# Other places in the unit for tiles, step products, routing pieces and scatters in a fused Mamba and mixture-of-experts kernel

## What was changed

No operation's shape changes. The step products 4 and 5 of each unit go from ScalarE to VectorE (`BY_SCALAR`). ScalarE's factors are issued 2 items ahead instead of 3, the loads of C are issued 6 items ahead instead of 12, and tiles, step products, the pieces of softplus, norm and routing, the scatters and some transfers stand at other items. In the steady units `e` goes from item 59 to 53 and `pf` from 55 to 57, so that the short TensorE products stand farther from each other.

```diff
--- before.py
+++ after.py
@@ -62,7 +62,7 @@
 HCS = 8
 CS = 6
 
-BY_SCALAR = (1, 3, 4, 5, 6)
+BY_SCALAR = (1, 3, 6)
 HALVES = (slice(0, HALF_ROWS), slice(HALF_ROWS, P))
 
 
@@ -328,39 +328,39 @@
         OWN = ["d2", "d3", "T2", "T3", "r0", "r1", "r2", "r3", "z0", "z1", "z2", "z3"]
         FIRST_OF = ("c0", "c2", "d0", "d2", "r0", "r2")
         ROUTING = ["o0", "o1", "t0", "t1", "lg", "pf"]
-        PLACE = [("x2", 0), ("T2", 1), ("d2", 2), ("d3", 2), ("c0", 6), ("c1", 6), ("x1", 8), ("x0", 9), ("T3", 11), ("z3", 11),
-                 ("o0", 11), ("o1", 14), ("z2", 19), ("z0", 20), ("z1", 20), ("r0", 22), ("r1", 22), ("c2", 26), ("c3", 26),
-                 ("low", 35), ("x3", 36), ("t0", 36), ("r2", 41), ("r3", 41), ("t1", 43), ("d0", 44), ("d1", 44), ("bc", 47),
-                 ("lg", 47), ("X2", 50), ("X0", 52), ("T0", 52), ("pf", 55), ("T1", 55), ("e", 59), ("X3", 59), ("X1", 61)]
-        A_AT = [m + -3 for m in range(ITEMS)]
+        PLACE = [("T2", 0), ("d2", 2), ("d3", 2), ("x2", 2), ("c0", 3), ("c1", 3), ("T3", 9), ("x1", 10), ("o0", 11), ("z3", 13),
+                 ("o1", 14), ("z1", 17), ("z0", 17), ("z2", 19), ("r0", 22), ("r1", 22), ("c2", 26), ("c3", 26), ("x0", 34),
+                 ("low", 35), ("t0", 35), ("x3", 39), ("r2", 41), ("r3", 41), ("t1", 43), ("d0", 44), ("d1", 44), ("bc", 46),
+                 ("lg", 47), ("T0", 48), ("X2", 51), ("X1", 52), ("e", 53), ("pf", 57), ("X3", 59), ("X0", 60), ("T1", 60)]
+        A_AT = [m + -2 for m in range(ITEMS)]
         FILL_AT = [2 * f + (-2, -3)[f % 2] for f in range(FILLS)]
         JOIN_AT = [2 * f + 0 for f in range(FILLS)]
         SUM_AT = [4 * (n // 2) + (7, 7)[n % 2] for n in range(2 * QUADS)]
-        STEPS_AT = [52, 52, 60, 61, 61, 75, 80, 85]
-        SCATTER_AT = (3, 7, 8, 9, 12, 13, 15, 19)
-        ADD_RELU_AT = (59, 60, 25, 26)
-        EXP_AT = (49, 15)
-        SUMS_AT = (17, 20)
-        SILU_AT = 35
-        LN_AT = (50, 18)
-        ENDS_AT, BOTH_AT = 60, 48
-        MAX_AT, INDEX_AT, IDS_AT, CHOOSE_AT, CANDIDATES_AT, REDUCE_AT, PLACES_AT, NOTED_AT = 53, 54, 54, 55, 57, 59, 60, 62
-        ROOT_AT, NORMALISE_AT = 27, 29
-        X_T_AT, HALO_IN_AT, HALO_OUT_AT = 42, 0, 40
+        STEPS_AT = [52, 52, 60, 61, 61, 76, 81, 81]
+        SCATTER_AT = (5, 7, 8, 9, 12, 13, 17, 20)
+        ADD_RELU_AT = (55, 59, 17, 28)
+        EXP_AT = (53, 3)
+        SUMS_AT = (16, 18)
+        SILU_AT = 36
+        LN_AT = (53, 18)
+        ENDS_AT, BOTH_AT = 61, 45
+        MAX_AT, INDEX_AT, IDS_AT, CHOOSE_AT, CANDIDATES_AT, REDUCE_AT, PLACES_AT, NOTED_AT = 53, 55, 55, 56, 58, 61, 61, 63
+        ROOT_AT, NORMALISE_AT = 23, 24
+        X_T_AT, HALO_IN_AT, HALO_OUT_AT = 27, 1, 42
         SKIP_AT = (25, 24, 43, 42)
-        SKIP_ADD_AT = (31, 44)
-        GATED_AT = (37, 36, 5, 6)
-        TOKENS_AT, ROWS_OUT_AT, BC_OUT_AT, PARTS_AT = 28, 41, 32, 40
-        C_AT = [4 * (n // 2) + n % 2 + -12 for n in range(2 * QUADS)]
+        SKIP_ADD_AT = (32, 44)
+        GATED_AT = (37, 38, 5, 4)
+        TOKENS_AT, ROWS_OUT_AT, BC_OUT_AT, PARTS_AT = 23, 39, 31, 42
+        C_AT = [4 * (n // 2) + n % 2 + -6 for n in range(2 * QUADS)]
         CARRY_AT = [4 * q + 5 for q in range(QUADS)]
-        LATER_BY = {'T0': 2, 'T3': 1, 'X2': 1, 'X3': 1, 'bc': 2, 'c0': 1, 'c1': 1, 'c2': 2, 'd0': 2, 'd1': 3, 'd2': 3, 'd3': 2, 'e': 1, 'lg': 1, 'low': 1, 'o0': 3, 'o1': 2, 'r0': 3, 'r1': 3, 'r2': 1, 'r3': 1, 't0': 2, 'x1': 1, 'x2': 1, 'x3': 4, 'z0': 2, 'z1': 2, 'z2': 1, 'z3': 4}
...
-        STEPS_FIRST = [38, 58, 61, 68, 74, 77, 85, 85]
-        SILU_FIRST, SKIP_ROWS_AT, TURN_AT, FILL_FIRST = (24, 29), 26, 14, 55
-        EXP_FIRST, LN_FIRST, ENDS_FIRST, BOTH_FIRST = 44, 52, 62, 28
+        LATER_BY = {'T0': 3, 'T1': 2, 'T2': 1, 'T3': 4, 'X0': 1, 'X1': 1, 'X2': 1, 'X3': 1, 'bc': 1, 'c0': 1, 'c1': 1, 'c2': 4, 'd0': 1, 'd1': 2, 'e': 1, 'lg': 2, 'o0': 3, 'o1': 4, 'pf': 1, 'r0': 4, 'r1': 4, 'r3': 4, 't0': 2, 'x2': 1, 'x3': 4, 'z1': 2, 'z3': 1}
...
+        STEPS_FIRST = [42, 39, 61, 55, 71, 77, 83, 83]
+        SILU_FIRST, SKIP_ROWS_AT, TURN_AT, FILL_FIRST = (25, 29), 56, 14, 62
+        EXP_FIRST, LN_FIRST, ENDS_FIRST, BOTH_FIRST = 43, 43, 63, 33
         ORDER, ORDER_FIRST, ORDER_SECOND = ({t: n for n, (t, _) in enumerate(places)} for places in (PLACE, PLACE_FIRST, PLACE_SECOND))
         INNER = len(PLACE)
```

More of the change, by code:

```diff
@@ L357, in mamba @@
-        PLACE_FIRST = [('x1', 3), ('x3', 7), ('x0', 7), ('x2', 9), ('c0', 15), ('c1', 15), ('c2', 19), ('c3', 19), ('low', 25), ('T0', 30), ('bc', 30), ('d0', 31), ('d1', 31), ('e', 34), ('T1', 38), ('X1', 40), ('X0', 50)]
-        PLACE_SECOND = [('T2', 1), ('c0', 1), ('c1', 1), ('d2', 6), ('d3', 6), ('z0', 12), ('Y2', 15), ('z3', 16), ('z1', 17), ('z2', 17), ('Y3', 18), ('T3', 21), ('r0', 22), ('r1', 22), ('c2', 26), ('c3', 26), ('low', 35), ('r2', 41), ('r3', 41), ('d0', 45), ('d1', 45), ('X2', 47), ('bc', 48), ('e', 51), ('X3', 52), ('T1', 56), ('X0', 56), ('T0', 58), ('X1', 60)]
@@ L359, in mamba @@
-        LATER_SECOND = {'T0': 1, 'T3': 1, 'X0': 3, 'X2': 3, 'Y3': 3, 'bc': 3, 'c2': 4, 'd0': 2, 'd1': 3, 'd3': 2, 'e': 2, 'lg': 5, 'low': 1, 'o1': 6, 'r0': 6, 'r1': 10, 'r2': 2, 'r3': 4, 't0': 4, 't1': 1, 'x0': 1, 'x1': 1, 'x2': 2, 'x3': 5, 'z0': 1, 'z2': 4}
-        LATER_FIRST = {'T0': 3, 'T1': 4, 'X0': 11, 'bc': 1, 'c2': 2, 'c3': 2, 'd0': 4, 'd1': 5, 'e': 2, 'low': 2, 'x0': 1, 'x1': 1, 'x2': 5}
-        STEPS_FIRST = [38, 58, 61, 68, 74, 77, 85, 85]
-        SILU_FIRST, SKIP_ROWS_AT, TURN_AT, FILL_FIRST = (24, 29), 26, 14, 55
@@ L363, in mamba @@
-        EXP_FIRST, LN_FIRST, ENDS_FIRST, BOTH_FIRST = 44, 52, 62, 28
+        LATER_BY = {'T0': 3, 'T1': 2, 'T2': 1, 'T3': 4, 'X0': 1, 'X1': 1, 'X2': 1, 'X3': 1, 'bc': 1, 'c0': 1, 'c1': 1, 'c2': 4, 'd0': 1, 'd1': 2, 'e': 1, 'lg': 2, 'o0': 3, 'o1': 4, 'pf': 1, 'r0': 4, 'r1': 4, 'r3': 4, 't0': 2, 'x2': 1, 'x3': 4, 'z1': 2, 'z3': 1}
+        PLACE_FIRST = [('x0', 1), ('x2', 2), ('x1', 8), ('x3', 8), ('c0', 16), ('c1', 16), ('c2', 22), ('c3', 22), ('low', 27), ('bc', 34), ('d0', 38), ('d1', 38), ('X0', 41), ('T1', 43), ('T0', 43), ('X1', 54), ('e', 56)]
@@ new lines, in mamba @@
+        PLACE_SECOND = [('d2', 0), ('d3', 0), ('T2', 0), ('z3', 1), ('c0', 3), ('c1', 3), ('z0', 9), ('Y2', 12), ('T3', 15), ('Y3', 18), ('z1', 19), ('r0', 22), ('r1', 22), ('z2', 23), ('c2', 27), ('c3', 27), ('low', 34), ('r2', 41), ('r3', 41), ('d0', 43), ('d1', 43), ('bc', 45), ('X2', 47), ('e', 48), ('X0', 52), ('X3', 55), ('T0', 57), ('T1', 59), ('X1', 61)]
+        LATER_SECOND = {'T0': 2, 'T1': 3, 'T2': 2, 'T3': 6, 'X2': 3, 'X3': 3, 'Y2': 4, 'Y3': 3, 'bc': 4, 'c0': 1, 'c1': 1, 'c2': 3, 'c3': 4, 'd0': 1, 'd1': 1, 'e': 1, 'lg': 5, 'low': 2, 'o1': 6, 'r0': 2, 'r1': 7, 'r2': 5, 'r3': 10, 't0': 4, 't1': 1, 'x0': 1, 'x1': 1, 'x2': 2, 'x3': 5, 'z0': 2, 'z1': 2, 'z2': 3, 'z3': 1}
@@ L364, in mamba @@
+        LATER_FIRST = {'T0': 8, 'T1': 3, 'X0': 8, 'X1': 3, 'bc': 2, 'c0': 3, 'c1': 4, 'c3': 2, 'd0': 3, 'd1': 4, 'e': 5, 'x0': 5, 'x1': 8, 'x2': 12, 'x3': 10}
+        STEPS_FIRST = [42, 39, 61, 55, 71, 77, 83, 83]
+        SILU_FIRST, SKIP_ROWS_AT, TURN_AT, FILL_FIRST = (25, 29), 56, 14, 62
+        EXP_FIRST, LN_FIRST, ENDS_FIRST, BOTH_FIRST = 43, 43, 63, 33
         ORDER, ORDER_FIRST, ORDER_SECOND = ({t: n for n, (t, _) in enumerate(places)} for places in (PLACE, PLACE_FIRST, PLACE_SECOND))
```

## The program it belongs to

```python
# Mamba layer
x_in, z = split(x @ in_proj_w.T + in_proj_b)
x_conv = silu(causal_conv4(x_in) + conv_b)
dt_low, Bm, Cm = split(x_conv @ x_proj_w.T)            # 64, 16, 16
dt = softplus(dt_low @ dt_proj_w.T + dt_proj_b)
def step(h, inp):                                       # over the 2048 positions
    A_bar = exp(dtt[..., None] * A)
    B_bar = (A_bar - 1.0) / safe_A * Bt[:, None, :]
    h = A_bar * h + B_bar * xt[..., None]
    y = einsum('bds,bs->bd', h, Ct) + D * xt
y = ys * silu(z)
x = layernorm(x + y @ out_proj_w.T + out_proj_b)
# mixture of experts
score = sigmoid(x @ gate_w + gate_b); best two, weights normalised to sum 1
x = layernorm(x + shared_mlp(x) + weighted sum of the two experts' mlp(x))
```

## The kernel as it stood

| | |
|---|---|
| time, median of 3 runs | 2211.55 us (2206.46 to 2212.96) |
| profiled execution, its own time | 2212.33 us |
| its span in the profile | 2210.4 us |
| granted TensorE clock, mean | 0.976 |
| busy: PE, DVE, ACT, POOL | 93%, 79%, 73%, 80% |
| Mamba units, about | the first 1760 us |
| one unit, about | 107 us |

### One profiled run, no edit

One profiled execution on the slowest core, in us unless ns is written; L12 is line 12 of the kernel. 1 busy time (PEld: TensorE's weight loads), 2 busy tenths in 40 slices (PEclk: granted clock), 3 DMA queues, 4 the chain that ended last, 5 costly groups with the idle time before them and its releaser, 6 DMA issues.

```text
span 2210.4 us, 68119 instructions
## 1 busy us (share of the span) xinstructions
PE 2056.2 (93%) x26550; PEld 1247.9 (56%) x26550; DVE 1741.9 (79%) x2900; ACT 1604.9 (73%) x3482; POOL 1776.1 (80%) x1696
## 2 busy tenths in 40 slices
PE   6999999999999999999999999999999888899996
PEld 3555555555555555555555555555555545788864
DVE  3898889898988888989898888898889894455456
ACT  5887778787878686868686868686868664466647
POOL 2897889888888989898989898989898983566554
PEclk9999999999999999999999999999999989999998
DMA  3232333333333333333233323232323353586568
GB/s 90 92 104 75 108 99 108 99 108 100 108 99 99 103 100 92 115 93 111 93 116 93 108 96 111 90 118 90 117 87 110 118 178 119 153 263 197 183 210 285
DMA packets 152700, 267.43 MB, mean 121 GB/s; under 512 B 26424, under 2 KB 65340, under 8 KB 151998
## 3 DMA queue, kind: packets, MB, share of 16 engines
q1 hardware_dynamic: 136878, 220.88, 32.5%
q0 software_dynamic: 14784, 42.16, 5.3%
q10 hardware_dynamic: 720, 0.05, 0.0%
HBM read 205.62 MB, written 57.39 MB: 119 GB/s over the span
## 4 chain that ended last, share of the span: by engine, by line
PE 50%; ACT 18%; DVE 14%; issue 10%; POOL 6%; DMA 1%; ACTq 0%; POOLq 0%; SPq 0%; another core or an unknown queue 0%; DVEq 0%
DVE h L1211 11%; PE g_ps L1003 9%; PE y_ps L964 9%; PE banks L1904 6%; ACT h L734 6%; POOL hc L656 5%; PE work L1055 4%; PE work L1052 3%; PE banks L1911 3%; PE work L1069 3%; PE work L1114 2%; PE banks L1954 2%; ACT b_steps L750 2%; PE banks L1893 2%; PE work L1025 1%
## 5 line engine op out<-in xcount | busy, mean ns | idle before, releaser
L656 POOL TENSOR_TENSOR hc<-h,c_rep 128x512 f32<-128x512 f32 x1024 | 1295.2, 1289 | 194.8 <-DVE h L1211 63.8
L1211 DVE TENSOR_TENSOR_SCAN h<-g_ps,carry,h 128x512 f32<-128x512 f32 x1024 | 1272.0, 1272 | 26.2 <-POOL y_gated L616 7.5
L734 ACT ACTIVATE h<-dt,a_mat 128x512 f32<-128x512 f32 x1024 | 696.5, 714 | 87.9 <-POOL hc L656 48.1
L1003 PEld LDWEIGHTS g_ps<-b_steps,x_conv_rows 64*64 64x64 f32 x16384 | 475.1, 134 | 271.5 <-issue 197.9
L1003 PE MATMUL g_ps<-b_steps,x_conv_rows 64*64 64x128 f32 x16384 | 545.5, 273 | 16.0 <-DVE h L1211 15.4
L964 PE MATMUL y_ps<-hc,dg_inv 64*64 64x512 f32 x2048 | 503.7, 609 | 2.8 <-DVE y_gated L1218 1.3
L965 PE MATMUL y_ps<-hc,dg_inv 64*64 64x512 f32 x2048 | 503.1, 609 | 0.0
L964 PEld LDWEIGHTS y_ps<-hc,dg_inv 64*64 64x64 f32 x2048 | 141.3, 137 | 234.7 <-issue 183.4
L1202 DVE TENSOR_TENSOR g_ps<-g_ps,minus_u 128x16 f32<-128x16 f32 x512 | 87.8, 171 | 196.0 <-PE g_ps L1003 195.1
L1694 POOL DMA_INDIRECT y_planes<-gathered,home x144 | 140.1, 973 | 124.1 <-DVE gathered L2133 100.4
L1904 PE MATMUL banks<-gathered,w_now 128*128 128x128 f32 x1152 | 158.2, 281 | 26.6 <-ACT w_now L1763 13.1
(11 more groups left out here) (273 smaller groups left out, 2636.9 us busy)
## 6 DMA issues: line engine op xcount, KB each, us to landing
c_rep<-bc_rows SPq DMA_DIRECT2D x512, 256.0 KB
gathered<-slot_rows SPq DMA_DIRECT2D x144, 129.5 KB
gathered<-y_planes SPq DMA_DIRECT2D x32, 512.0 KB, 7.5
w_up<-in_x_t SPq DMA_DIRECT2D x16, 512.0 KB, 6.1
x_raw<-in_x_tok SPq DMA_DIRECT2D x16, 512.0 KB, 4.9
out<-x_t SPq DMA_DIRECT2D x16, 512.0 KB, 3.1
x_t_rows<-y_gated SPq DMA_DIRECT2D x15, 512.0 KB, 5.1
x_t<-x_t_rows POOLq DMA_DIRECT2D x12, 512.0 KB
```

The lines of the kernel that those rows point to most:

```text
L656: nc.gpsimd.tensor_tensor(hc[:, at_all % HCS], h[:, at_all % SLOTS], c_rep[:, at % CS], ALU.mult).then_inc(hc_ready, 1)
L734: nc.scalar.activation(h[:, (ITEMS * u + m) % SLOTS], dt[:, c], ACT.Exp, scale=a_mat[:, c, s:s + 1]).then_inc(factor_ready, 1)
L1003: one = nc.tensor.matmul(g_ps[some, e, r * T + k * P:r * T + (k + 1) * P], x_rows[rows, c, k, some], steps_of, start=True, stop=True)
L1211: nc.vector.tensor_tensor_scan(slot, du, slot, carry[:, batch(u), c, s:s + 1], ALU.add, ALU.mult).then_inc(scanned, 1)
```

## Forecast, written ahead of the run

No engine alone was taken as the bound, but waits between in-order queues, TensorE nearest. 18 us won less 7 lost left 11, and new places 5: 2211.5 - 11 - 5, about 2196 us, range 2160 to 2228 us.

## On the chip

Slower: a run takes 0.74% more time than it did.

The change made the kernel 0.7% slower: 2226.44 us (median of 10 runs, 2223.96 to 2234.97) against 2210.86 us for the kernel before in the same runs, a ratio of 1.0074 with a 95% interval of 1.0061 to 1.0088. The profiled execution took 2228.04 us, with a span of 2226.2 us and a mean granted TensorE clock of 0.977.

The account below looks back on a forecast made before the run.

Parts of the forecast that it names:

- no engine alone is the bound: In the Mamba units TensorE comes nearest, 102.3 to 104.0 us busy of 107; waits between in-order queues lose the time.
- the term of 7 us lost: VectorE gains two step products a unit at 1.12 us, 36 us in all, costing about 7 us on the chain.
- the term of 18 us won: ScalarE loses 16 operations of 340 ns a unit, 87 us in all; two fifths of 44 us on the chain won.
- the term of 5 us won: New places empty the banks earlier, against scans with less reserve: about 5 us won, estimated by feel from TensorE's idle time.
- TensorE's own busy time would stay: On TensorE, busy time was to stay as it was, since its products are the same.
- The rival: VectorE's added products hit back-to-back scans, two items' reserve fails ScalarE's bursts: 36 us lost, 18 won, about 2230 us; slower 0.24.

## Review

### Why the prediction was wrong

**The outcome and its main cause.** The kernel was forecast to take 2196 us, 0.7% faster; it took 2226.44 us, 0.7% slower. The time lies within the range that was given (2160 to 2228 us), near its slow end; the direction was wrong. The cause is the new places of the loads and of the work that waits for them: C loaded 6 items ahead instead of 12, the store of the norm's rows ahead of the loads of the parts, GpSimd's product of the parts three items earlier. With these four numbers alone put back, the changed kernel took 2156.53 us, a ratio of 0.9752 to the kernel before, where the change has 1.0074. They cost 3.2% of the time, about 70 us, and hid a gain of 2.5%, about 55 us, of the rest of the change.

**The step that failed: queued loads without a term in the sum.** The prediction held that no engine alone is the bound, and that a unit loses time where one in-order queue holds back another. That was right. It did not look at the queue that decided, the DMA queue of SyncE, which has no row of busy time on the page. In it loads of C stand behind the store of the B and C rows, which waits for the tile `low`. With 12 items of lead the next loads were already out when the queue stopped; with 6 they were not, and GpSimd waited for C 74.0 us in all, 5.5 us in the unit looked at. The same number changed alone in the kernel before gave 86.8 us of such waits and made it 2.0% slower. The diff shows the new places of the loads of C, of the norm's store and of the parts, but they had no term in the sum: they were put at nothing without a reason, and cost about 70 us. With C's loads alone put back in the changed kernel the ratio stayed at 1.0088, since the parts, now behind the norm's store, came late instead: GpSimd waited 6.15 us for them in the unit looked at.

**Step products on VectorE (the term of 7 us lost).** The price taken was 1.12 us each, so 36 us more busy time, a fifth of it felt. Measured, VectorE's products took 143.1 us in all against 55.4 us, 88 us more. The two moved products took 0.9 and 1.0 us in the mean of units 3 to 13, close to the price. Most of the rest was an old one, product 0 of each unit, at item 52, with 4.9 us against 1.3 us. It runs long because GpSimd, held up by the late load, then multiplies without a pause, and the product ends only after GpSimd's stretch: 801.06 to 807.44 us beside a stretch of GpSimd from 798.25 to 806.9 us. With the four load places put back it took 0.67 us, and all of VectorE's products 86.8 us, 31 us more than before: the 36 us were well priced for a kernel whose loads come in time. The same product made by ScalarE instead, with the loads left late, gave a ratio of 0.9979, 0.95% less than the change; so the blocked product is one way in which the late loads cost time, and not all of their 3.2%. The trace of the changed kernel points the same way: units 12 and 13, where product 0 took only 1.7 and 1.2 us, were about 1 us shorter than units 3 to 11 (112.2 against 113.1 us), though in them product 2 was long instead. An operation's mean duration in the profile before is the price only as long as its neighbour on GpSimd stays where it is.

The page "SBUF — State Buffer" of the Trainium skill, section "Who interferes with whom", says that a VectorE instruction with two inputs in SBUF contends with a GpSimd instruction that reads SBUF, and that one with at most one SBUF input, outside the modes that use both ports, does not. The trace of the kernel after agrees on both: the step products, with two, range from 0.66 to 6.4 us, and the products for the skip connection, with one input in PSUM, stay at 661 to 667 ns through the whole kernel after. The section "Summary: rules for kernel authors" of that page of the Trainium skill says that the second to issue blocks until the first finishes; here the product outlasted not one GpSimd operation of 1.3 us but four or more in a row, and the measurement decides.

**Step products off ScalarE (the term of 18 us won).** ScalarE's busy time on them fell from 159.1 to 96.6 us, 62 us and not 87. The price of 340 ns for each of 256 operations counted time in which they overlap: in two units of the kernel before, 72 of them were busy for 17.9 us, not 24.5 us. What that was worth by itself no run shows. With products 4 and 5 given back to ScalarE, the changed kernel took 2298.86 us, 2.7% more; product 7, at item 17, then met a stretch of GpSimd and took 7.2 us instead of 0.67 us, which is enough to cover the 5.7 us by which the unit grew. So that run says little about the two moved products. That they are not what made the change slower is shown by the kernel with the four load places put back, which keeps them on VectorE and is 2.5% faster than the kernel before.

**New places of the tiles (the term of 5 us won).** Everything of the change but the load places is worth 55 us; the prediction's three terms (18 won, 7 lost, 5 won) made 16 us. How the 55 us divide among them no run shows, but the new places were an estimate by feel, and TensorE shows what it left out. The prediction held that TensorE's own busy time would stay. From the kernel before to the changed kernel with the four load places put back it fell from 2056.2 us to 2032.9 us, which is 23 us of the 56 us by which the span shrank, and its idle time fell by 32 us. The granted clock goes with this. In the kernel before it fell to half, for 3.4 or 6.8 us, around item 51 of 8 of the 16 units; in the unit shown here TensorE was busy throughout and had just done a run of short products. With the four load places put back the clock is full from 155 to 1650 us, which is units 2 to 13. The kernel before, and then the changed kernel with the loads put back (after the length of the stretch the busy times of PE, PEld, DVE, ACT and POOL, then clock, DMA share and GB/s):

```profile
677.00:683.00 6.00, 6.00 (x102) 4.73 (x94) 5.81 (x7) 5.91 (x11) 5.88 (x6) 0.99 0.75 260
683.00:690.00 7.00, 7.00 (x44) 3.02 (x43) 4.32 (x8) 4.54 (x15) 3.94 (x5) 0.52 0.22 75
```

```profile
776.00:782.00 6.00, 6.00 (x62) 3.26 (x60) 5.71 (x11) 5.59 (x14) 4.89 (x5) 1.00 0.33 90
782.00:788.00 6.00, 6.00 (x111) 4.07 (x113) 4.52 (x14) 5.38 (x17) 5.20 (x6) 1.00 0.37 90
788.00:794.00 6.00, 6.00 (x82) 3.04 (x74) 5.96 (x8) 5.36 (x15) 5.97 (x6) 1.00 0.32 81
```

In the changed kernel the fall was only moved, to items 54 to 59, and it came in each of units 0 to 11. In the unit shown it came where TensorE had waited for the late routing counts:

```profile
811.00:816.00 5.00, 1.78 (x42) 1.06 (x34) 4.93 (x14) 2.32 (x11) 4.53 (x6) 1.00 0.32 101
816.00:820.00 4.00, 4.00 (x56) 2.96 (x59) 2.54 (x4) 4.00 (x12) 4.00 (x5) 0.57 0.11 36
```

As the clock has two levels, 1.2 and 2.4 GHz, the means of 0.976 (before), 0.977 (after) and 0.989 (loads put back) stand for about 106, 102 and 47 us at the lower one (twice what is missing to 1, times the span). If all the work in those stretches ran at half speed, 55 us less of them would give 27 us of the 70 us that the load places cost; that is an estimate. TensorE's busy time agrees with it: the changed kernel, the same with the four load places put back, and the changed kernel with product 0 made by ScalarE had

```profile
PE 2060.3 (93%) x26550; PEld 1270.7 (57%) x26550; DVE 1821.8 (82%) x2932; ACT 1515.7 (68%) x3226; POOL 1781.0 (80%) x1696
PE 2032.9 (94%) x26550; PEld 1259.1 (58%) x26550; DVE 1763.6 (82%) x2932; ACT 1517.5 (70%) x3226; POOL 1789.4 (83%) x1696
PE 2040.7 (92%) x26550; PEld 1260.9 (57%) x26550; DVE 1762.0 (80%) x2916; ACT 1544.3 (70%) x3354; POOL 1778.6 (80%) x1696
```

So of the cost of the load places about 27 us are TensorE's slower work and the rest, 44 us, its waits. Product 0 on ScalarE took 20 us off TensorE's busy time, at a mean clock of 0.986 in that trace, and nothing off its idle time (spans of 2226.2 and 2210.4 us), as the scans now waited 55.8 us for factors behind ScalarE's products. No run holds the clock fixed, and the ends of matmuls are modelled, so this division is read from the profiles and not shown by a run.

**The rival.** The slower outcome named in the prediction, all 36 us of VectorE's added products felt, came near in time (2230 us) by luck and not in cause: with the added products kept and the load places put back, the kernel took 2156.53 us.

### What to carry to other kernels

When places in an in-order program are moved, write down for each load what stands ahead of it in its queue and what that waits for; the lead in items counts only from there, and putting one load right can leave the next one behind the same kind of stop. Price a VectorE operation with two SBUF inputs by the stretch without a pause that GpSimd may be in beside it (6.4 us here, where the longest in the profile before was 2.7 us), not by its mean, and keep it out of stretches in which GpSimd catches up. A bundle that moves the time little should be taken apart by queue: here a loss of 3.2% hid a gain of 2.5%.

### What the runs showed of the hardware

- The same VectorE multiplication, 128x512 fp32 from SBUF, took from 0.66 to 7.7 us over the runs. It did not slip in between back-to-back GpSimd operations: one that began at 801.06 us lasted until 807.4 us, while GpSimd's seven multiplications ended at 806.9 us. In the other order GpSimd was held, and less: its multiplication that began while a product of 0.67 us ran took 1.52 us instead of 1.28 us. Scans and products with one input in PSUM kept their 1.27 and 0.67 us.
- The granted TensorE clock fell to half for several us after a wait of 3.16 us in the changed kernel, and, in the unit of the kernel before shown above, without any idle time that the profile shows, behind a run of short products (128x16 and 16x16).
